# Input weights' low halves and ternary pieces' rounding on GpSimd, last exponents copied directly behind the exponential

### Which function is being tuned?

```python
proj = xn @ in_proj_w.T                       # z, x, B, C, dt
xc = silu(conv_b + sum(conv_w[k] * xp[:, k:k + s] for k in range(4)))
dA = exp(A * dt_t)
h = dA * h + B_t[..., :, None] * x_t[..., None, :]
y_t = einsum('bhnp,bhn->bhp', h, C_t) + D_param * x_t
y = _rms(y) * silu(z)
out = y @ out_proj_w.T
...
s = mean(abs(w))                              # feed-forward weights
wq = round(tanh(w / (s + EPS))) * arctanh(s)  # ternary
```

### Which lines change?

Four things are moved. The subtraction that makes the low halves of the input weights (`wi_lo`) runs on GpSimd in slots 8 to 11, behind `h_dec`, instead of on VectorE; before the first group it stays on VectorE. The rounding of the ternary pieces runs on GpSimd, at the end of slots 4, 7, 13 and 15. The semaphore of the low halves is split in two, one for the output weights (still VectorE) and one for the input weights, and the waits follow. ScalarE copies the last exponents (`e_last`) directly behind the exponential, where it did so after `x_dec`, `g_hi` and `sq`. In slot 15 VectorE waits for the last tanh before it replaces `inv_now`.

```diff
@@ SyncE
             def load_weights(g, n, src):
                 if n < 2:
-                    wait(sp, piece_done, 4, g, 0)
-                    wait(sp, w_lo_done, 6, g, 4)
+                    if isinstance(g, int) and g == 0:
+                        sp.wait_ge(wi_lo_done, 4)
+                    else:
+                        wait(sp, piece_done, 4, g, 0)
                 elif n < 4:
                     wait(sp, piece_done, 4, g, n - 1)
                 else:
-                    wait(sp, w_lo_done, 6, g, 4 + n - 1)
+                    wait(sp, wi_lo_done, 4, g, 4 + n - 3)
 ...
                 if i >= 2 and not exists(g, SLOTS):
                     wait(sp, piece_done, 4, g, i - 1)
+                elif i < 2:
+                    wait(sp, wo_lo_done, 2, g, i + 1)
                 else:
-                    wait(sp, w_lo_done, 6, g, 4 + i + 1 + (2 if i >= 2 else 0))
+                    wait(sp, wi_lo_done, 4, g, 4 + i + 1)
@@ TensorE
                     if i % BATCH == 0:
-                        wait(pe, w_lo_done, 6, g, (6 if i else 0) + j + 1)
+                        wait(pe, wi_lo_done, 4, g, (4 if i else 0) + j + 1)
@@ ScalarE
                     act.activation(m_t[:, (s + 1) % 2, :, :], m_t[:, (s + 1) % 2, :, :], ACT.Exp, scale=-1.0
                                    ).then_inc(e_done, 1)
+                    wait(act, e_done, 16, g, s + 2)
+                    wait(act, xdec_done, 12, g, state_count((s - 1) // CHUNKS, (s - 1) % CHUNKS))
+                    act.activation(e_last[:, (s + 1) % 2, :].unsqueeze(2), m_t[:, (s + 1) % 2, :, P - 1:P], ACT.Identity
+                                   ).then_inc(elast_done, 1)
 ...
                     act.activation(sq[:, :, (s - 1) % 2, :], y[:, :, :], ACT.Square).then_inc(sq_done, 1)
-                if exists(g, s + 1):
-                    wait(act, e_done, 16, g, s + 2)
-                    wait(act, xdec_done, 12, g, state_count((s - 1) // CHUNKS, (s - 1) % CHUNKS))
-                    act.activation(e_last[:, (s + 1) % 2, :].unsqueeze(2), m_t[:, (s + 1) % 2, :, P - 1:P], ACT.Identity
-                                   ).then_inc(elast_done, 1)
@@ VectorE
-                if 8 <= s < 12 and exists(g, SLOTS):
-                    weight_lo(g, s - 6)
-                if s in PIECE_SLOTS:
-                    round_piece(g, PIECE_SLOTS.index(s))
 ...
                 if s == 15 and exists(g, SLOTS):
+                    wait(dve, tanh_done, 4, g, 4)
                     tables(g + 1)
@@ GpSimd
                         else:
                             state = h_next
+                        if s in PIECE_SLOTS and not isinstance(g, int):
+                            wait(pool, tanh_done, 4, g, PIECE_SLOTS.index(s) + 1)
+                            wait(pool, piece_stored, 4, g, PIECE_SLOTS.index(s), 16)
                         wait(pool, h_done, 12, g, state_count(i, q) - 1)
                         if q == 0:
                             wait(pool, cdec_done, 16, g, s + 2)
                         pool.tensor_tensor(h_dec[:, :, :], state[:, :, :],
                                            e_row[:, :, P - 1:P].to_broadcast([P, GH, HEAD]), ALU.mult
                                            ).then_inc(hdec_done, 1)
+                if 8 <= s < 12 and exists(g, SLOTS):
+                    n = s - 8
+                    wait(pool, w_hi_done, 6, g, 4 + 2 + n + 1)
+                    pool.tensor_tensor(wi_lo[:, n, :, :].rearrange("p c m -> p (c m)"), stage[:, n % 2, :],
+                                       wi_hi[:, n, :, :].rearrange("p c m -> p (c m)"), ALU.subtract
+                                       ).then_inc(wi_lo_done, 1)
+                if s in PIECE_SLOTS:
+                    n = PIECE_SLOTS.index(s)
+                    if isinstance(g, int):
+                        wait(pool, tanh_done, 4, g, n + 1)
+                        wait(pool, piece_stored, 4, g, n, 16)
+                    pool.tensor_scalar(piece[:, :], stage[:, n % 2, 0:PIECE], MAGIC, -MAGIC, ALU.add, ALU.add
+                                       ).then_inc(piece_done, 1)
```

More of the change, by code:

```diff
@@ L559, in mixer @@
         h_in = sem("h_in")
-        w_hi_done, w_lo_done = sem("w_hi"), sem("w_lo")
+        w_hi_done, wo_lo_done, wi_lo_done = sem("w_hi"), sem("wo_lo"), sem("wi_lo")
         par_done = sem("par")
@@ L624, in load_weights @@
                 else:
-                    wait(sp, w_lo_done, 6, g, 4 + n - 1)
+                    wait(sp, wi_lo_done, 4, g, 4 + n - 3)
                 sp.dma_start(stage[:, n % 2, :], src).then_inc(raw_in[n % 2], 16)
             def load_piece(g, i):
+                src = d["w_ffn"][g, :, i * PIECE:(i + 1) * PIECE]
                 if i >= 2 and not exists(g, SLOTS):
                     wait(sp, piece_done, 4, g, i - 1)
-                else:
-                    wait(sp, w_lo_done, 6, g, 4 + i + 1 + (2 if i >= 2 else 0))
-                sp.dma_start(stage[:, i % 2, 0:PIECE], d["w_ffn"][g, :, i * PIECE:(i + 1) * PIECE]
-                             ).then_inc(raw_in[i % 2], 16)
+                elif i < 2:
+                    wait(sp, wo_lo_done, 2, g, i + 1)
+                else:
+                    wait(sp, wi_lo_done, 4, g, 4 + i + 1)
+                sp.dma_start(stage[:, i % 2, 0:PIECE], src).then_inc(raw_in[i % 2], 16)
             def store_piece(g, i):
@@ L671, in body @@
                         if n >= 4:
-                            wait(sp, w_lo_done, 6, 0, n - 3)
+                            wait(sp, wi_lo_done, 4, 0, n - 3)
                         sp.dma_start(stage[:, n % 2, :], d["w_in"][0, n - 2]).then_inc(raw_in[n % 2], 16)
@@ L794, in body @@
                 if s == 2:
-                    split_products(p_o[:, :], (y_hi, w_lo, (w_lo_done, 6, g, 6)), begun=True).then_inc(o_done, 1)
+                    split_products(p_o[:, :], (y_hi, w_lo, (wo_lo_done, 2, g, 2)), begun=True).then_inc(o_done, 1)
             groups(pe, body)
@@ L899, in _, with output_weight_lo @@
         def _(dve):
-            def weight_lo(g, n):
+            def output_weight_lo(g, n):
                 wait(dve, w_hi_done, 6, g, 4 + n + 1)
[L903 to L910, removed]
+                dve.scalar_tensor_tensor(out=wo_lo[:, n, :], in0=stage[:, n % 2, :],
+                                         scalar=half[:, 6 * n + 5:6 * n + 6], in1=wo_hi[:, n, :],
+                                         op0=ALU.mult, op1=ALU.subtract).then_inc(wo_lo_done, 1)
             def parameters(g):
@@ L930, in tables @@
                 dve.tensor_copy(inv_now[:, :], k["inv_all"][:, bass.ds(g, 1)]).then_inc(tables_done, 1)
[L932 to L937, removed]
             def add_output(g, s):
@@ L948, in body @@
                     tables(0)
-                    for n in range(2, 6):
-                        weight_lo(-1, n)
+                    for n in range(4):
+                        dve.wait_ge(w_hi_done, n + 1)
+                        dve.tensor_tensor(wi_lo[:, n, :, :].rearrange("p c m -> p (c m)"), stage[:, n % 2, :],
+                                          wi_hi[:, n, :, :].rearrange("p c m -> p (c m)"), ALU.subtract
+                                          ).then_inc(wi_lo_done, 1)
                 if exists(g, s - 1):
@@ L1001, in body @@
                 if s == 1:
-                    weight_lo(g, 0)
+                    output_weight_lo(g, 0)
                 if exists(g, s):
@@ L1028, in body @@
                 if s == 1:
-                    weight_lo(g, 1)
+                    output_weight_lo(g, 1)
                 if s == 2:
```

### What does the profiler show before the change?

The page is one execution under the profiler, slowest core; times in us unless marked ns, Lnnn a source line. Parts: engine busy times, 40 slices in busy tenths (PEclk is TensorE's granted clock), DMA queues, the critical chain, the costliest instruction groups (busy, mean ns, idle before and its releaser), DMA issues. The chain is left out here.

```text
span 1631.6 us, 33191 instructions
## 1 busy us (share of the span) xinstructions
PE 1447.5 (89%) x8683; PEld 1045.0 (64%) x8706; DVE 1338.5 (82%) x2761; ACT 1162.4 (71%) x2889; POOL 565.9 (35%) x631
## 2 busy tenths in 40 slices
PE   3467899999999999999999999999999995389997
PEld 1246677776777777677776777777777773144443
DVE  5843798897988989888898889988898896788885
ACT  3542788777777777787787877868778773378886
POOL 5340133333333333333333324334233332145542
PEclk9978999999999999999999999999999997699999
DMA  8612344333333433443343443444434334400000
GB/s 282 219 63 71 98 120 127 115 120 119 112 121 118 122 111 120 119 117 124 111 124 108 123 118 110 126 114 121 116 111 125 124 92 166 183 7 23 23 19 33
DMA packets 103422, 182.61 MB, mean 112 GB/s; under 512 B 18112, under 2 KB 27712, under 8 KB 101504
## 3 DMA queue, kind: packets, MB, share of 16 engines
q1 hardware_dynamic: 102000, 177.06, 34.8%
q0 software_dynamic: 1280, 4.20, 1.0%
HBM read 165.35 MB, written 15.86 MB: 111 GB/s over the span
## 5 line engine op out<-in xcount | busy, mean ns | idle before, releaser
L835 ACT ACTIVATE m_t<-cum_row,cum_col 128x128 f32<-128x128 f32 x768 | 244.3, 390 | 47.3 <-issue 27.5
L727 PE MATMUL p_proj<-x_hi,wi_hi 128*128 128x512 f32 x768 | 236.5, 430 | 31.9 <-DVE conv L978 23.9
L1056 POOL TENSOR_TENSOR g_lo<-gate,g_hi 128x256 fp32r<-128x256 f32 x192 | 148.4, 773 | 213.1 <-issue 175.4
L991 DVE TENSOR_TENSOR m_t<-m_t,cb 128x512 f32<-128x512 f32 x192 | 160.1, 834 | 75.1 <-ACT e_last L860 74.7
L974 DVE SCALAR_TENSOR_TENSOR conv<-p_proj,half,conv 128x511 f32<-128x511 f32 (+2 forms) x288 | 214.5, 745 | 6.9
L727 PE MATMUL p_proj<-x_lo,wi_hi 128*128 128x512 f32 x768 | 212.3, 399 | 0.0
L727 PE MATMUL p_proj<-x_hi,wi_lo 128*128 128x512 f32 x768 | 211.2, 397 | 0.0
L1050 POOL TENSOR_TENSOR y_acc<-y_acc,sq 128x256 f32<-128x256 f32 x192 | 157.5, 820 | 124.1 <-ACT sq L856 116.6
L727 PEld LDWEIGHTS p_proj<-x_hi,wi_hi 128*128 128x128 f32 x768 | 136.9, 190 | 77.3 <-DVE conv L978 41.7
L1072 POOL TENSOR_TENSOR h_dec<-h_next,e_row 128x256 f32<-128x256 f32 x96 | 85.2, 888 | 276.9 <-DVE h_next L1025 276.9
L727 PEld LDWEIGHTS p_proj<-x_hi,wi_lo 128*128 128x128 f32 x768 | 145.6, 190 | 35.8
(11 more groups left out here) (182 smaller groups left out, 2891.5 us busy)
## 6 DMA issues: line engine op xcount, KB each, us to landing
cum_row<-cum_scratch SPq DMA_DIRECT2D x192, 256.0 KB, 3.3
e_row<-ecum_scratch SPq DMA_DIRECT2D x192, 256.0 KB, 3.5
w_raw<-in_w_ffn SPq DMA_DIRECT2D x12, 1024.0 KB, 8.1
stage<-in_w_in SPq DMA_DIRECT2D x48, 256.0 KB, 3.6
stage<-in_w_ffn SPq DMA_DIRECT2D x48, 256.0 KB, 3.9
stage<-in_w_out SPq DMA_DIRECT2D x24, 256.0 KB, 3.5
tern_scratch<-piece SPq DMA_DIRECT2D x48, 128.0 KB, 2.2
tern<-tern_scratch SPq DMA_DIRECT2D x12, 512.0 KB, 5.9
```

The costliest lines, as they stand in the source:

```text
L727: last = pe.matmul(out, w[c], x[c], start=(p == 0 and c == 0 and not begun), stop=(p == len(passes) - 1 and c == len(w) - 1 and not more))
L835: ins = act.activation(m_t[:, (s + 1) % 2, h, :], cum_row[:, h, :], ACT.Relu, scale=-1.0, bias=cum_col[:, at, h:h + 1])
L991: dve.tensor_tensor(m_now, m_now, k["cb"][:, (s + 1) % SLOTS, :].unsqueeze(1).to_broadcast([P, GH, P]), ALU.mult).then_inc(m_done, 1)
L1056: pool.tensor_tensor(g_lo[:, (s - 1) % 2, :, :], gate[:, :, :], g_hi[:, (s - 1) % 2, :, :], ALU.subtract).then_inc(glo_done, 1)
```

### How fast was the old version?

| What | Value |
|---|---|
| Median of 3 runs | 1627.17 us (1625.56 to 1630.53) |
| The profiled execution's own time, its span | 1635.1 us, 1631.6 us |
| Busy: TensorE, VectorE, ScalarE, GpSimd | 89%, 82%, 71%, 35% |
| Mean granted clock of TensorE | 0.973 |
| One group of the mixer's loop | 100.1 us |
| 600 to 1000 us: TensorE idle before its projection, ended by VectorE's convolution | 9.5 us |
| 600 to 1000 us: ScalarE's copy of the last exponents, 64 times | 12.3 us, 192 ns each |
| 600 to 1000 us: VectorE's `c_dec` idle, ended by the load of `e_row` | 13.8 us, 14 times |
| GpSimd's product of 128x512 fp32 (feed-forward block, L1345) | 1504 ns |
| Load of `cum_row`, of `e_row`: issue to landing | 3.3 us, 3.5 us |

### What did the forecast say?

The prediction took TensorE, idle 3.9 us a group in the loop, as the bound. From 1627 us it took off 16 and added 5 for late fetches, 1616 us; it predicted 1617 us, between 1604 and 1637 us.

### Faster or slower?

Change in run time: +6.1%.

The changed kernel takes 1729.27 us (median of 4 runs, 1723.30 to 1731.91) against 1628.85 us of the kernel before, measured beside it; the ratio is 1.0607, with a 95% interval of 1.0584 to 1.0629. It is 100 us slower. The profiled execution's span is 1726.6 us.

A forecast was written before the change was run, and what follows sets the result against it.

The forecast's parts named there:

- What bounds the kernel: In the mixer's loop TensorE is busy 96.13 of 100 us; all its idle time is 3.9 us a group.
- The gain of 16 us: Twelve loop groups: 1.0 us each from TensorE's convolution waits and 0.3 us around the loop's start, 1.3 us x 12.
- two slots with a subtraction: The two slots in which VectorE also subtracts input weights; they lose 0.37 and 0.33 us.
- that wait was slack: VectorE's m_t waits for the last exponents' copy, 5 us a group; its removal counts nothing by itself.
- I count 0.4 us a group, 5 us: Cost of SyncE's exponent fetches going out late behind the piece's store, three or four times a group.
- about 1 us on GpSimd: Each of the four roundings a group moved to GpSimd was put at about 1 us.
- 1 to 1.5 us: How far a rounding behind h_dec pushes back SyncE's fetch of the next exponents, three or four times a group.
- about 2 us of slack: TensorE's slack where the exponents are fetched late, taken to absorb most of the delay.
- The strongest way to the other side: Late fetches reach TensorE in full, 4 x 1.2 us a group less 1.3: 42 us more, 1669 us; slower 0.25.
- Longer instructions of VectorE: Beside GpSimd's added work, VectorE's m_t takes longer: an estimated 1 us more a group, mostly in slack.

### Why the kernel became slower, and the prediction was wrong

The main cause of the 100 us is an order in SyncE's queue, made costly by the move of the rounding. SyncE stores each rounded piece ahead of its fetches of `cum_row` (for ScalarE's `m_t`) and `e_row` (for VectorE's `c_dec`), and loads the output weights, which wait for the last piece, ahead of them too. With the rounding on GpSimd, behind `h_dec`, the piece is ready 3.9 to 6.9 us later in its slot, and the fetches of the slots in which this wait stands ahead of them (0, 5, 8 and 14) go out 1.4 to 4.3 us later, each counted from TensorE's `p_y` of the slot, in one group of each trace. With the rounding left on GpSimd and only the store and those loads moved behind the fetches, the kernel took 1613.4 us instead of 1729.3: 116 us for the order alone. With the rounding put back on VectorE and the queue's order left as it was, it took 1620.8 us. With only the rounding moved in the kernel before, it took 1745.0 us, in a single execution, against 1633.1.

- **What bounds the kernel: right.** The forecast held that TensorE is busy 96 of 100 us in the loop and that no more than its 3.9 us of idle time a group can be won. The best of the kernels run, with everything on GpSimd and the queue's order mended, has TensorE busy 97.6 of 100 us and is 1.2% faster than the kernel before.
- **The gain of 16 us: right in kind; its size is not isolated.** It was to come from TensorE's waits for the convolution, 1.0 us a group, and 0.3 us around the loop's start. With the low halves on GpSimd, the stretch from slot 10's `p_y` to slot 12's falls from 13.3 us to between 12.0 and 12.3 us a group, whether the rounding is on VectorE or, with the order mended, on GpSimd. The ratio of 0.9881 is 19 us, but part of that may come from the order: in the kernel before, too, the store held SyncE's queue for 27.3 us in 400, and no run mends the order there. The forecast named two slots with a subtraction as the ones in which TensorE idles; VectorE subtracts in four, and in the other two TensorE lost 0.03 us at most. The early copy of the last exponents brought nothing measurable (1631.1 us against 1633.1, 0.9988 with an interval of 0.9973 to 1.0003), though it took VectorE's wait from 20.1 to 3.1 us in 400: as forecast, that wait was slack. With the low halves on GpSimd as well and the rounding on VectorE, the kernel took 1620.8 us, 0.7% or 11 us faster.
- **The step that failed: "I count 0.4 us a group, 5 us" for the late fetches.** The mechanism was named, the store ahead of the fetch of the exponents, and its size was wrong by more than twenty times: it cost 116 us, and between 767 and 985 us a group grew by 9.0 us in spite of the gain.
- **Why it was so small on paper.** First, the rounding was put at about 1 us on GpSimd; it took 2.05 us. Secondly, its place was not costed: on VectorE it ended 2.2 us behind the start of slot 4's `p_y`, on GpSimd it stands behind `h_dec` and ended 6.1 us behind it. In slot 8 the forecast's "1 to 1.5 us" of lateness came to 2.9 us for `e_row` and 3.4 us for `cum_row`. Thirdly, the forecast looked at the fetch of `e_row` only. That of `cum_row` stands in the same queue behind the same store and feeds ScalarE; with only it late the kernel took 1693.4 us, with only `e_row` late 1677.2. Fourthly, "about 2 us of slack" was TensorE's distance to `c_dec` in a full slot; a wait of 4.2 to 4.5 us, as in the slot traced, is twice that, and what VectorE and ScalarE have behind it in their queues, the convolution and `x_dec`, comes late too.
- **The strongest way to the other side** was forecast as this mechanism, at 1669 us, and a slower kernel (by over 0.3%) had a chance of 0.25. The loss came by this way. It was put at 1.2 us a store, four times a group, and so even its time was 60 us short.

Longer instructions of VectorE beside the added work on GpSimd were forecast as 1 us a group, mostly slack. The size was too small, and it was slack all the same. In four groups in the middle of the loop VectorE was busy 350.3 us before and 342.8 us with all of the work on GpSimd and the order mended. Only 7.5 us are gone, though the instructions that left had taken 21.7 us, so the others took 14.2 us more, 3.6 us a group (`c_dec` 785 ns instead of 693). That GpSimd's work beside them is the reason is argued, not shown. That kernel is the fastest of all even so.

### What carries over to other kernels?

When an operation moves to another engine, follow its signal, not its duration: who waits for it, and what stands behind that wait in an in-order queue. A DMA queue that many streams share is such an engine; what goes out of it should stand in the order in which its conditions come true, and a store that nobody is waiting for goes behind the fetches that the next slot needs. Removed idle time is worth nothing until the bounding engine's own wait is shown to be its consequence.

### What did the hardware show that was not expected?

- The rounding, an addition and a subtraction of constants on 128x512 fp32 to bf16, took 417 ns on VectorE and 1923 ns on GpSimd by the medians, 4.6 times as long, and 549 and 2052 ns by the means from 600 to 1000 us, 3.7 times. The subtraction of two 128x512 tensors took 1407 ns on GpSimd against 809 on VectorE by the means. The Trainium skill's page "GPSIMD Engine Reference", section "Engine selection", puts two-input operations on GpSimd at about twice VectorE's time and one-input ones at roughly line rate. For two inputs the trace agrees (1.7 times); for this operation with one input it differs, and the measurement decides. By the page's rule the rounding would have been the cheaper of the two to move; it was the dearer.
- The two late fetches overlap in part: 64 us and 80 us alone, 116 us together.
- VectorE hardly gained from what was taken off it: 21.7 us of its instructions left in four groups, and it was busy only 7.5 us less: its other instructions became longer, while GpSimd was busy 50.4 us more.
